# GpSimd adds up the query products of a step of a gated linear attention kernel by halves, in place of two VectorE reductions

### What does this kernel compute?

```python
def step(S, ins):
    q_t, k_t, v_t, a_t, b_t = ins
    read = jnp.einsum('bhk,bhkv->bhv', k_t, S)
    err = read - v_t
    S = a_t[:, :, None, :] * S - b_t[:, :, None, None] * k_t[..., None] * err[:, :, None, :]
    o_t = jnp.einsum('bhk,bhkv->bhv', q_t, S)
    return (S, o_t)
```

### What was edited?

GpSimd gets `query_sums`: it adds the products in place by halves, twice for the low tokens of a block (the second into `OR`) and three times for the high ones. It runs after `query_weights` of the next step, and at a tile's first step before `outputs`. VectorE's two reductions are gone, in slots 0 and 1 and at the end of a tile. The semaphore `or_in` is now raised by GpSimd.

```diff
+            def query_sums(n):
+                low = PN[:, :, 0:16].rearrange("p n (t j) -> p n t j", t=4)
+                high = PN[:, :, 16:48].rearrange("p n (t j) -> p n t j", t=4)
+                pool.wait_ge(o_in, n + CR)
+                pool.wait_ge(out_step, n * 2 + 1)
+                tt(low[:, :, :, 0:2], low[:, :, :, 0:2], low[:, :, :, 2:4], ALU.add).then_inc(sum_step, 1)
+                pool.wait_ge(out_step, n * 2 + 2)
+                tt(high[:, :, :, 0:4], high[:, :, :, 0:4], high[:, :, :, 4:8], ALU.add).then_inc(sum_step, 1)
+                pool.wait_ge(sum_step, n * 4 + 1)
+                tt(OR[:, :, 0:4], low[:, :, :, 0], low[:, :, :, 1], ALU.add).then_inc(sum_step, 1)
+                pool.wait_ge(sum_step, n * 4 + 2)
+                tt(high[:, :, :, 0:2], high[:, :, :, 0:2], high[:, :, :, 2:4], ALU.add).then_inc(sum_step, 1)
+                pool.wait_ge(sum_step, n * 4 + 4)
+                tt(OR[:, :, 4:8], high[:, :, :, 0], high[:, :, :, 1], ALU.add).then_inc(or_in, 1)
...
                     if post and st[2] == 0:
+                        query_sums(number(st) - 1)
                         outputs(number(st) - 1, 1 - par, NS - 1, (NS - 1) % 2)
                     query_weights(number(st), st[2] % 2)
+                    if st[2]:
+                        query_sums(number(st) - 1)
                     if n1:
                         prepare(n1)
                     if st[2]:
                         outputs(number(st) - 1, par, st[2] - 1, (st[2] - 1) % 2)
...
             tiles(pool, body)
+            query_sums(NT * NS - 1)
             outputs(NT * NS - 1, 1, NS - 1, (NS - 1) % 2)
...
-            def out_low_sum(n):
-                dve.wait_ge(out_step, n * 2 + 1)
-                dve.wait_ge(o_in, n + CR)
-                dve.tensor_reduce(OR[:, :, 0:4], PN[:, :, 0:16].rearrange("p n (t j) -> p n t j", t=4), X, ALU.add)
-
-            def out_high_sum(n):
-                dve.wait_ge(out_step, n * 2 + 2)
-                dve.tensor_reduce(OR[:, :, 4:8], PN[:, :, 16:48].rearrange("p n (t j) -> p n t j", t=4), X, ALU.add).then_inc(or_in, 1)
...
                     if i == 0:
                         bases(n, par, c)
-                        if c:
-                            out_low_sum(n - 1)
-                    if i == 1 and c:
-                        out_high_sum(n - 1)
...
-                        if c == NS - 1:
-                            out_low_sum(n)
-                            out_high_sum(n)
                         next_state(n)
```

More of the change, by code:

```diff
@@ L158, in attention @@
         solve, filled, out_step, gm_step = sem("solve"), sem("filled"), sem("out_step"), sem("gm_step")
+        sum_step = sem("sum_step")
         decay_step, decays_in, d0_step, d0_in, w_in, inv_step, inv_in, nq_in, xo_in, o_in, uz_in = (sem(n) for n in (
@@ L369, in body @@
                         outputs(number(st) - 1, par, st[2] - 1, (st[2] - 1) % 2)
-            for x in (decays_in, d0_in, w_in, inv_in, nq_in, o_in, uz_in):
+            for x in (decays_in, d0_in, w_in, inv_in, nq_in, o_in, uz_in, or_in):
                 pool.sem_inc(x, CR)
@@ L997, in body @@
                         pre_slot(tile + 1, 1 - par, s - 1)
-            for x in (gsm_in, xs_in, st_b, or_in):
+            for x in (gsm_in, xs_in, st_b):
                 dve.sem_inc(x, CR)
```

### What does the profiler show before the change?

How to read it: one execution, slowest core, us unless ns; L and a number is a source line. 1 busy time by engine, 2 the same in 40 slices (tenths; PEclk the granted TensorE clock), 3 DMA queues, 4 the chain that set the end, 5 groups by cost and what they waited for, 6 DMA issues and landing times. The chain is left out here.

```text
span 4828.5 us, 74713 instructions
## 1 busy us (share of the span) xinstructions
PE 4118.3 (85%) x20890; PEld 3052.5 (63%) x20890; DVE 3589.7 (74%) x9099; ACT 1884.3 (39%) x4065; POOL 2739.4 (57%) x3000
## 2 busy tenths in 40 slices
PE   4788888888888888888888888888875999999998
PEld 2556565656565565656555655656554888888887
DVE  2688787878778787878777787878765477777767
ACT  3244443534344444534344444445321233333332
POOL 1656555555555555555555555555635667767763
PEclk7699889998989889988989898989967999999999
DMA  4222322222223223222222222222213233333332
GB/s 166 90 85 84 89 79 79 90 78 80 90 75 93 76 75 93 76 95 73 85 80 84 76 93 76 85 84 83 85 60 134 88 118 113 118 117 113 117 96 87
DMA packets 187136, 441.69 MB, mean 91 GB/s; under 512 B 84073, under 2 KB 92649, under 8 KB 176369
## 3 DMA queue, kind: packets, MB, share of 16 engines
q1 hardware_dynamic: 180592, 420.40, 27.4%
q0 software_dynamic: 6144, 16.79, 1.1%
HBM read 394.15 MB, written 42.99 MB: 91 GB/s over the span
## 5 line engine op out<-in xcount | busy, mean ns | idle before, releaser
L622 PE MATMUL bank<-wo,ident 128*128 128x256 f32 x2398 | 779.3, 446 | 46.6 <-DVE XQ L830 46.6
L290 POOL TENSOR_TENSOR R<-R 128x128 f32<-128x128 f32 x128 | 85.0, 664 | 1095.9 <-ACT R L406 1095.9
L1441 DVE TENSOR_TENSOR e_hs<-e_g,e_hs 128x512 fp32r<-128x512 f32 x248 | 504.3, 2034 | 170.3 <-ACT e_hs L1325 170.3
L622 PEld LDWEIGHTS bank<-wo,ident 128*128 128x128 f32 x2398 | 489.2, 221 | 167.2 <-DVE XQ L830 68.6
L608 PE MATMUL bank<-ident,UF 128*128 128x128 f32 x1024 | 240.2, 321 | 286.8 <-DVE UF L877 280.7
L437 ACT COPY uT<-bank 128x256 f32<-128x256 f32 x512 | 189.9, 371 | 727.2 <-PE bank L608 726.4
L911 DVE SCALAR_TENSOR_TENSOR acc<-bank,taps,acc 128x256 f32<-128x256 f32 x768 | 369.3, 481 | 96.8 <-ACT acc L442 75.5
L1202 POOL TENSOR_TENSOR e_w<-e_raw,e_one 128x2048 fp32r<-128x2048 f32 x75 | 295.0, 3933 | 254.7 <-PE dn L1282 247.5
L608 PEld LDWEIGHTS bank<-ident,UF 128*128 128x128 f32 x1024 | 130.9, 158 | 469.5 <-DVE UF L877 345.3
L1263 PE MATMUL up<-e_xs,e_w 128*128 128x512 f32 x992 | 394.0, 397 | 13.5 <-issue 11.7
L1325 ACT CAST e_hs<-e_g 128x512 fp32r<-128x512 f32 x248 | 153.9, 621 | 628.9 <-DVE e_g L1439 626.7
(11 more groups left out here) (218 smaller groups left out, 10672.8 us busy)
## 6 DMA issues: line engine op xcount, KB each, us to landing
Gk<-gram_d SPq DMA_DIRECT2D x128, 1024.0 KB, 6.8
Gq<-gram_d SPq DMA_DIRECT2D x128, 1024.0 KB, 9.0
e_raw<-in_w SPq DMA_DIRECT2D x75, 1024.0 KB, 4.9
e_xr<-xg_d SPq DMA_DIRECT2D x23, 512.0 KB, 5.7
yg_d<-e_ys SPq DMA_DIRECT2D x23, 512.0 KB, 6.5
xg_d<-PN SPq DMA_DIRECT2D x15, 768.0 KB, 10.1
xT<-in_xT SPq DMA_DIRECT2D x17, 256.0 KB, 6.2
xt<-in_x SPq DMA_DIRECT2D x16, 256.0 KB, 6.2
```

The costliest lines, as they stand in the source:

```text
L622: mm(bank[1][:, 256:512], ident[:, :], wo[:, 0, :], start=True, stop=True)
L1441: tt(hs[:, f % 3, 1, :], g[:, f % 2, :], hs[:, f % 3, 0, :].bitcast(F32), ALU.subtract).then_inc(lo_in, 1)
```

### How fast was the old version?

| | before |
|---|---|
| time, median of 3 runs | 4841.95 us (4823.06 to 4861.48) |
| profiled execution: time, span | 4830.2 us, 4828.5 us |
| mean granted TensorE clock | 0.903 |
| TensorE matmul busy | 4118.3 us (85%) |
| VectorE busy | 3589.7 us (74%), 9099 instructions |
| GpSimd busy | 2739.4 us (57%), 3000 instructions |
| ScalarE busy | 1884.3 us (39%) |
| 200 to 3600 us (the scan): TensorE, VectorE, GpSimd busy | 2884.89, 2686.16, 1879.51 us of 3400 |

### What was predicted before the run?

The prediction took the scan to be bound by a loop over blocks between VectorE and TensorE, without GpSimd. Gains of 56, 34 and 21 us made 111, less 20 gave 4842 - 91 = 4751 us, range 4680 to 4825.

### Faster or slower?

Change in run time: -3.4%.

| | before | after |
|---|---|---|
| time, median of 3 runs | 4841.95 us (4823.06 to 4861.48) | 4679.18 us (4675.2 to 4689.3) |
| ratio, 95% interval | | 0.9662 (0.9627 to 0.9697) |
| profiled execution: time, span | 4830.2, 4828.5 us | 4689.3, 4687.5 us |
| mean granted TensorE clock of it | 0.903 | 0.913 |

A forecast was written before the change was run, and what follows sets the result against it.

The forecast's parts named there:

- GpSimd has room for five additions in its idle time ahead of the decay table: Each scan step: five additions, about 4.1 us, fit GpSimd's 8.2 us idle time, so the decay table starts no later.
- the low sum brings 0.5 us in each of 112 steps, 56 us: Slot 0, where VectorE is late and TensorE's transpose waits 0.50 us: 0.5 of the low sum's 0.68 us counts, 56 us.
- a quarter of the high sum counts, 34 us: Slot 1, where TensorE is still at side work: a quarter of 1.21 us counts over 112 steps, 34 us.
- the tile ends bring 1.3 us each, 21 us: At the 16 tile ends both sums stand ahead of the new state: 1.3 us each, 21 us.
- I take 20 us off the gain for this and for a denser TensorE with a lower granted clock: Whole kernel: 20 us deducted for a possibly late decay table at a tile's first step and a lower TensorE clock.
- Together that is 111 us: Scan: gain from low sum 56 us, high sum 34 us and tile ends 21 us, before the 20 us deduction.
- The predicted rival, a loop held by TensorE throughout at a lower clock with 4900 us: GpSimd's weights delayed at tile starts, lower clock, TensorE holds the loop: about 4900 us; slower by over 1% had 0.07.

### Why was the prediction right in direction and too small?

The main cause of the measured outcome is VectorE's time inside the tile, both sums together. A step of the scan is solved in four slots; the low sum stood in slot 0 and the high sum in slot 1 of seven of a tile's eight steps. With these two left out of the kernel before and done by nobody it took 4709.92 us (0.9723 of its time, 134 us less), of the 163 us that the change brought. With GpSimd's additions in place but VectorE loaded as before, the kernel took 4871.95 us, and nothing of the gain was left.

- That GpSimd has room for five additions in its idle time ahead of the decay table: right. They were priced at 4.1 us a step and took 3.35, the idle time fell from 8.2 to 4.6 us, and the changed kernel without the additions was no faster (4689.26 us).
- That the low sum brings 0.5 us in each of 112 steps, 56 us: the size is near (left out alone it brought 46 us), with luck. It was read from a 0.50 us wait of TensorE for VectorE in a tile's second step, and left out alone the sum makes the slot in that step only 0.06 us shorter on average, because VectorE then waits for TensorE; in the other six steps it is 0.4 to 0.7 us.
- That a quarter of the high sum counts, 34 us, because TensorE is busy with side work behind it: the size is right (37 us left out alone), the reason holds in the step that was read and not in most. There the following slot got 0.2 us shorter; in the other six steps it got 0.8 to 1.25 us shorter, and over the tile the slots behind those gave as much back.
- That the tile ends bring 1.3 us each, 21 us: somewhat high. Left out alone they brought 14 us.
- The step that failed is "I take 20 us off the gain for this and for a denser TensorE with a lower granted clock". The clock went up, from a median of 0.898 in 31 executions of the kernel before to 0.913 and more, and in those 31 executions 3.51 us go with each thousandth. By that slope, an estimate, 0.015 * 3512 = 53 us of the 163 go with the clock where 20 were taken off, and the two together are about the whole miss of 72 us. Some 110 us are left for the work taken away, near the 111 to which the terms added up. TensorE's transposes waited 231.6 us in all for a solved block, against 280.7 before, and TensorE's idle time in all fell from 710 to 641 us; that the shorter waits raised the clock is argued, not shown. Clock and work can't be told apart fully: a saved microsecond on VectorE may also be what keeps the clock up, and no run here held the clock fixed.
- "Together that is 111 us" failed as a method, though its total came out. The parts were priced one by one and added, but the two sums inside the tile, priced at 90 us, bring 83 us alone, one plus the other, and 134 together. Most of the difference lies in the third and fourth steps of a tile. There a block handed over earlier by one sum alone meets a late partner. With the low sum left out, VectorE's gate operation (the last tile's output times its gate, two inputs in SBUF) stands behind a GpSimd operation and takes 1.55 us in one such step, against 0.50 with both left out. With the high sum left out, TensorE is at 1.2 GHz and at its side work in 9 of 30 such steps, and the transpose starts about 4 us after its block. Slots 1 to 3 of these steps took 16.9 us on average before, 16.2 and 18.2 with either sum left out, and 15.4 with both. The microseconds of this account and of the clock's are in part the same; the two are not to be added.

The predicted rival, a loop held by TensorE throughout at a lower clock with 4900 us, did not come. One piece of it did: in a step of the changed kernel VectorE waits 0.83 us for TensorE's read where it was late itself before.

### What carries over to other kernels?

In a loop that passes between two engines with side work of their own, price parts that are removed together as one: a part alone can be given back at the next meeting, and two together can get past it. A transpose that waits for nothing in one step tells about that step alone; go through all positions of the repeating pattern, and through several repetitions, before a fraction is put on a term. Don't assume that a denser TensorE gets a lower clock: here its waits became shorter and the granted clock rose. Take the price of the clock from tiles or executions of the kernel before that ran at different clocks. GpSimd's idle time ahead of its next wait was free room here, where what it makes is needed late.

### What did the runs show of the hardware?

A VectorE operation that reads two tensors from SBUF (the gate operation, 128x256) takes 0.48 us alone, and up to 1.59 us with the low sum and 2.54 us with the high sum left out, when it starts just behind a GpSimd operation: in the steps shown it ends 0.27 to 0.28 us after GpSimd's does. The multiplication ahead of it, with one of its inputs in PSUM, takes 407 to 423 ns in every execution of three traces (low, high and both left out). The Trainium skill, in "SBUF — State Buffer", section "SBUF: two separate sides", says that VectorE with two SBUF inputs and a GpSimd operation that reads SBUF contend for a shared pair of ports, which is an exclusive lock, and that the one that starts first keeps it for its whole instruction. The traces here agree as to who goes first: the gate operation ran for 1.55 us where it began 0.05 us after a GpSimd operation of 1.32 us, and for 0.50 us where 0.23 us of GpSimd's operation were left, and there GpSimd's pair of operations took 1.89 us in place of 1.71. They also show that not all of the 0.48 us comes after the wait, since the operation ends 0.28 us behind GpSimd's.
